# Expert logits summed on VectorE, ranks placed two batches back, and SyncE's transfers for the next batch in another order

## The chip, the cores and the metric

The kernel runs on one core of one Trainium2 chip. The metric is the device time of one execution in microseconds (us), as the median of several runs. The input is 32 batches of 100 tokens of width 128, with a context of 1,444 rows for each batch.

## The reference, cut to what matters

```python
x = x + cross_attention(layernorm(x), ctx)      # 16 heads of 8; 32 x 100 queries, 32 x 1444 keys
# then the mixture of experts on y = layernorm(x), 8 experts, 128 -> 512 -> 128
logits = y @ centroids.T                        # (3200, 8)
assign = argmax(logits, axis=-1)                # the first of equal maxima
disp   = y of the token                         # for the chosen expert alone
xn     = (disp - mean) * rsqrt(var + 1e-5) * ln_g[e] + ln_b[e]
out    = x + disp + relu(xn @ W1[e] + b1[e]) @ W2[e] + b2[e]
```

## The kernel before, in words

The work has two stages. **Stage one** goes through the 32 batches: attention of a batch, then the residual, the layer norm and the choice of the expert for its 100 rows, which are then written to a table in HBM (`y_dram`), each row to the next free place of its expert's region. **Stage two** goes through 32 tiles of 128 rows of that table, each tile with one expert's weights.

TensorE's order of work in stage one is written out by hand. A batch has 16 units of scores and weighted values. `batch` (in the tensor block) goes through them in pairs: the scores of the two units that come two later (L1178, 24 small bf16 matmuls; each unit's exponentials are one ScalarE instruction, L569), then a **job** for the even slot, then the weighing of two units (L1217, shown as 24 float32 matmul passes), then a job for the odd slot. `SLOT` says which job lies in which of the 16 slots. `JOBS` is their order in a batch: K0, K1, K2 project the next batch's keys in three chunks (L1108), V0, V1, V2 its values (L1127; V2 belongs to the batch itself), OT, OX and O turn the last batch's output and multiply it by `wo` (L1141, L1154, L1134), Q projects the queries (L1119). R0, R1 and R2 are the choice of expert for the rows of the batch before: R0 (slot 9) transposes the normalized rows `y_s` (L1159), R1 (slot 13) multiplies them by the centroids into eight logits a row (L1164), R2 (slot 15) multiplies the one-hot choice by a triangular matrix and a matrix of ones (L1170, L1171), which gives each row's rank among the rows of its expert and the batch's counts.

All jobs share one PSUM bank, `AUX_BANK`. A job's matmul waits until VectorE has read the one before (`aux_free`), and VectorE waits for the matmul (`aux_ps`). TensorE's other work goes on between jobs, but TensorE takes its instructions in order: a job whose bank is not yet free holds up all that follows.

VectorE's order is `batch` in the vector block, one straight list: split K0 into bf16 parts (cast L683, subtract L692, cast L699), normalize the output (L736 to L739), copy it with the next queries (`take_both`, L753), copy V2 (L713, L718, and a one-element memset, L722, that frees the bank), residual (L760), K1 with the row norm inside (L768, L773, L776), the statistics of a later batch's queries (L635), copy V0, `y_variance` (L780), `query_variance` (L640), copy R0's result to `yT` (`take_yT`, L790), split K2, `query_norm` (L646), `y_norm` (L785), copy V1, bias (L653), `choose` (five small instructions, L796 to L801, from the maximum to `onehot`), split the queries (L669 to L673), `place_rows` (L806, L807), copy the attention's output (L726), `pick_rows` (L813 to L815, which ends with the rows' addresses `slot_i`). A `Chain` is a semaphore by which an instruction waits for the one before it on the same engine.

GpSimd makes the third bf16 part of each key chunk (L315), the inverse deviations (L334 and L336, L345 and L347, L328 and L330: an addition and a power each), the sum of the rows for the table (L343), and the indirect DMA of the rows (`store_rows`, L359), which waits for `slot_i`. SyncE issues the DMAs in one list (`batch` in its block): chunk 2 of the next context once V2's matmuls have read the old one (L436), six terms of the query operand for the first half of the heads' tiles (L458), six of the key operand (L453), the activations (L462), chunks 0 and 1 of the context after next behind V0 and V1 (L436), then the second halves of both operands (L458, L443) after the batch's last scores.

Kinds of batch: "first" is batch 0, "middle" batches 1 to 29, "late" 30, "last" 31 (no keys, no queries), and "after" what is left for the rows of batch 31. After that the counts become a table of tiles (L953 to L973). The empty places of each region are filled with padding rows by eight DMAs (`store_pads`, L519), whose start waits for the counts through batch 29 (`t_pad`, L935), since later rows overwrite the padding.

Of the kernel before, what the change touches and what calls it, by code (L numbers as in the profile page):

```python
# [22 lines left out]
ALU = mybir.AluOpType  # L23
ACT = mybir.ActivationFunctionType
AX = mybir.AxisListType
# [36 lines left out]
def by_side(wT):  # L62

    new = wT.copy()
    for h in range(H):
# [13 lines left out]
JOBS = ["K0", "OT", "OX", "V2", "O", "K1", "V0", "R0", "K2", "V1", "R1", "Q", "R2"]  # L79
SLOT = {"K0": 0, "OT": 2, "OX": 3, "T": 3, "V2": 4, "O": 5, "K1": 6, "V0": 8, "R0": 9, "K2": 10, "V1": 12, "R1": 13,  # L80
        "Q": 14, "R2": 15}
# [11 lines left out]
    "again": ["T", "Q", "O", "R0", "R1", "R2"],  # L93
}
FIRST_JOB, BASE = {}, 0
for _kind, _batches in (("before", 1), ("first", 1), ("middle", B - 3), ("late", 1), ("last", 1),
                        ("after", 1), ("again", B)):
    FIRST_JOB[_kind], BASE = BASE, BASE + _batches * len(KINDS[_kind])


def job(b, name, kind):

    at = FIRST_JOB[kind] + KINDS[kind].index(name)
    if kind == "middle":
        return (b - 1) * len(JOBS) + at
# [21 lines left out]
def build(nc, x, ctxT, wqT, wkT, wvT, woT, bo, centT, pack, w2, b2, ident, rank, headmask, lower, ids, first_row,  # L127
          prefix, tile_row, pad_row, out):
    with ExitStack() as stack:
# [11 lines left out]
        cent_s = sb("cent_s", [D, E])  # L141
# [23 lines left out]
        x1_s, y_s, yT = sb("x1_s", [N, D]), sb("y_s", [N, D]), sb("yT", [D, N])  # L165
# [18 lines left out]
        class Carver:  # L184
# [4 lines left out]
            def __call__(self, shape, dt=F32):  # L189
# [10 lines left out]
                if len(names) > 1:  # L200
# [34 lines left out]
                  ("wo", wo_s[:, :], woT), ("cent", cent_s[:, :], centT), ("lower", lower_s[:, :, :], lower),  # L235
# [26 lines left out]
        r_chain, r_var_in, r_std, r_norm, r_hot, r_slot, r_id, p_chain, rp_chain = sems(  # L262
            "r_chain r_var_in r_std r_norm r_hot r_slot r_id p_chain rp_chain")
# [15 lines left out]
        X_STEPS, R_STEPS, Q_STEPS, O_STEPS = 2, 8, 2, 3  # L279
        block = stack.enter_context(nc.Block())  # L280

        class Chain:


            def __init__(self, eng, s, i, per):
                self.eng, self.s, self.i, self.per, self.n = eng, s, i, per, 0

            def __call__(self, ins):
                self.n += 1
                assert self.n <= self.per  # L290
                ins.then_inc(self.s, 1)
                self.eng.wait_ge(self.s, self.i * self.per + self.n)

        @block.gpsimd
        def _(pool):
# [66 lines left out]
            def batch(b, other, rows_before, ahead):  # L362
# [11 lines left out]
                if rows_before is not None:  # L374
                    store_rows(b - 1, b - 1, other)
# [1081 lines left out]
```

## Time and profile before

| | |
|---|---|
| median of 3 runs | 887.73 us (887.1 to 887.74) |
| the profiled execution | 887.99 us |
| its span in the trace | 886.2 us |
| stage one | to about 802 us |
| stage two, with the change-over | about 802 to 886 us |
| busy over the span | PE 846.7, ACT 609.5, PEld 560.8, DVE 534.7, POOL 278.8 us |

PE is TensorE's matmuls, PEld its weight loads, DVE VectorE, ACT ScalarE, POOL GpSimd, SPq SyncE's queue. Busy times say how much an engine had to do, not what the time hangs on; matmuls are pipelined and their ends are modelled. The sum to be made is one against the profiled execution; the 1.8 us between its span and its time lie outside the trace. In a timeline, a row is a start, a length, an engine, a line, an operation, what it writes and reads, and a count; in brackets stands the idle time just before it and who ended it. Consecutive starts on TensorE say what a piece of work costs better than lengths do, since the lengths overlap.

### The profile page before, as it was taken

What the parts mean: (1) busy time and instruction counts of PE and PEld (TensorE: products, weight loads), DVE (VectorE), ACT (ScalarE), POOL (GpSimd) and SP (SyncE); (2) the same over time, 40 slices, a digit from 0 to 9 for tenths busy, and PEclk for the clock granted to TensorE, in tenths of its full rate; (3) what the DMA queues carried; (4) which work ended last, traced back from release to release, by engine and by line L of the source; (5) the groups of instructions that cost most, each with busy time, mean ns of one, the idle gap of its engine ahead of it and who ended that gap; (6) DMA issues with size and microseconds to landing.
All of it is one profiled execution on the core that took longest, in us unless ns stands there. A gap on an engine that the chain in (4) does not pass through costs nothing.

```text
span 886.2 us, 38786 instructions
## 1 busy us (share of the span) xinstructions
PE 846.7 (96%) x14361; PEld 560.8 (63%) x14362; DVE 534.7 (60%) x1670; ACT 609.5 (69%) x642; POOL 278.8 (31%) x492
## 2 busy tenths in 40 slices
PE   7999999999999999999999999999999999976995
PEld 4556666666666666666666666666666666644995
DVE  6446666666666666666666666666666666534553
ACT  1667777777777777777777777777777777751553
POOL 3223223332233333222333223332322333212543
PEclk8899999999999999999999999999999999987998
DMA  7556566665566665566666556666566666784882
GB/s 174 115 131 149 129 149 151 144 153 133 135 143 151 140 142 135 140 133 151 146 149 146 134 134 150 148 144 139 133 137 141 151 142 152 192 202 119 224 235 86
DMA packets 146029, 130.78 MB, mean 148 GB/s; under 512 B 67072, under 2 KB 131659, under 8 KB 145994
## 3 DMA queue, kind: packets, MB, share of 16 engines
q1 hardware_dynamic: 141330, 124.71, 60.5%
q0 software_dynamic: 3136, 5.08, 2.2%
q10 hardware_dynamic: 1528, 0.56, 0.3%
q8 instruction: 19, 0.31, 0.2%
q14 instruction: 16, 0.13, 0.1%
HBM read 41.24 MB, written 8.68 MB: 56 GB/s over the span
## 4 chain that ended last, share of the span: by engine, by line
PE 72%; DVE 12%; issue 8%; DMA 2%; SPq 2%; DVEq 1%; ACT 1%; POOL 0%; ACTq 0%; POOLq 0%
PE ps L1217 21%; PE ps L1178 16%; PE ps L1108 10%; PE ps L1127 8%; PE ps L1367 3%; PE ps L1381 3%; DVE arena L692 3%; PE ps L1141 2%; DMA arena<-arena 2%; PE ps L1134 2%; DVE arena L699 1%; PE ps L1119 1%; DVE arena L713 1%; DVE y_stats L776 1%; SPq L458 1%
## 5 line engine op out<-in xcount | busy, mean ns | idle before, releaser
L569 ACT ACTIVATE arena<-ps 128x1200 f32<-128x1200 f32 x512 | 571.5, 1169 | 213.2 <-PE ps L1178 213.0
L1217 PE MATMUL ps<-arena 128*17 128x200 f32 x6144 | 311.7, 335 | 0.0
L1217 PEld LDWEIGHTS ps<-arena 128*17 128x17 f32 x6144 | 154.5, 97 | 143.6 <-issue 79.0
L1178 PE MATMUL ps<-arena 64*128 64x100 bf16 x6144 | 194.2, 206 | 4.8 <-DMA arena<-arena 2.9
L1178 PEld LDWEIGHTS ps<-arena 64*128 64x128 bf16 x6144 | 154.8, 94 | 52.9 <-issue 24.1
L315 POOL TENSOR_TENSOR arena<-arena 128x512 bf16<-128x512 f32 (+1 forms) x96 | 108.4, 1129 | 111.3 <-DVE arena L699 111.2
L683 DVE CAST arena<-ps 128x512 bf16<-128x512 f32 (+1 forms) x96 | 63.3, 659 | 88.1 <-PE ps L1108 86.3
L1127 PE MATMUL ps<-wv_s,arena 128*128 128x128 f32 (+1 forms) x768 | 115.0, 289 | 0.0
L1108 PE MATMUL ps<-arena,wk_s 128*128 128x512 f32 (+1 forms) x192 | 105.7, 634 | 0.5 <-DMA arena<-in_ctxT 0.5
L713 DVE COPY arena<-ps 128x512 f32<-128x512 f32 (+1 forms) x96 | 62.0, 646 | 66.1 <-PE ps L1127 58.9
L1127 PEld LDWEIGHTS ps<-wv_s,arena 128*128 128x128 f32 (+1 forms) x768 | 91.0, 185 | 12.3 <-issue 0.7
L359 POOL DMA_INDIRECT y_dram<-row,slot_i x32 | 34.0, 1061 | 200.1 <-DVE slot_i L815 192.4
L608 ACT ACTIVATE arena<-ps,arena 128x128 f32<-128x128 f32 x128 | 36.5, 368 | 49.7 <-PE ps L1367 48.9
L334 POOL TENSOR_TENSOR r_var<-r_mv,eps_s 100x1 f32<-100x1 f32 x32 | 6.1, 191 | 197.2 <-DVE r_mv L768 197.2
L692 DVE TENSOR_TENSOR arena<-ps,arena 128x512 f32<-128x512 f32 (+1 forms) x96 | 63.3, 659 | 5.9
L417 POOL DMA_INDIRECT out_x<-arena x32 | 31.1, 972 | 42.6 <-DVE arena L1071 40.0
L699 DVE CAST arena<-arena 128x512 bf16<-128x512 f32 (+1 forms) x96 | 39.9, 416 | 3.2
L1108 PEld LDWEIGHTS ps<-arena,wk_s 128*128 128x128 f32 x192 | 29.6, 193 | 9.9 <-issue 1.7
L1367 PE MATMUL ps<-arena 128*128 128x128 f32 x256 | 34.1, 276 | 1.3 <-DVE arena L1058 1.2
L1381 PE MATMUL ps<-w_s,arena 128*128 x256 | 34.4, 277 | 0.0
L1367 PEld LDWEIGHTS ps<-arena 128*128 128x128 f32 x256 | 31.1, 192 | 2.3 <-DVE arena L1058 2.0
L1381 PEld LDWEIGHTS ps<-w_s,arena 128*128 128x128 f32 x256 | 31.2, 192 | 0.7 <-issue 0.4
(118 smaller groups left out, 646.2 us busy)
## 6 DMA issues: line engine op xcount, KB each, us to landing
arena<-arena SPq DMA_DIRECT2D x192, 192.0 KB, 3.7
arena<-arena SPq DMA_DIRECT2D x192, 169.0 KB
arena<-in_ctxT SPq DMA_DIRECT2D x64, 256.0 KB, 3.5
arena<-arena SPq DMA_DIRECT2D x380, 25.0 KB, 1.9
arena<-in_pack SPq DMA_DIRECT2D x32, 259.0 KB, 3.3
arena<-in_ctxT SPq DMA_DIRECT2D x32, 210.0 KB, 2.4
arena<-y_dram SPq DMA_DIRECT2D x32, 128.5 KB, 3.0
y_dram<-pad_s SPq DMA_DIRECT2D x8, 385.5 KB, 8.0
```

Of the source, the lines that this page charges most:

```text
L315: nc.gpsimd.tensor_tensor(kparts[par][:, 2, m0:m0 + mn], krest[j][:, 0:mn], kparts[par][:, 1, m0:m0 + mn], ALU.subtract).then_inc(k_split, 1)
L569: nc.scalar.activation(probs[u % PSLOTS], ps[:, r:r + UB, 0:4 * N], ACT.Exp, scale=SCALE)\
L683: nc.vector.tensor_copy(kparts[par][:, 0, m0:m0 + mn], ps[:, bank, 0:mn]).then_inc(k_steps, 1)
L692: nc.vector.tensor_tensor(krest[j][:, 0:mn], ps[:, bank, 0:mn], kparts[par][:, 0, m0:m0 + mn], ALU.subtract)\
L699: nc.vector.tensor_copy(kparts[par][:, 1, m0:m0 + mn], krest[j][:, 0:mn]).then_inc(k_steps, 1)
L713: ins = nc.vector.tensor_copy(va[:, t0:t0 + whole, :, 0:VW - 1], ps[:, bank, 0:whole * D].rearrange("m (t p d) -> m t p d", t=whole, p=HP) ...
L1108: nc.tensor.matmul(ps[:, bank, 0:mn], wk_s[:, :], ctx_s[:, m0:m0 + mn], start=True, stop=True)\
L1127: last = nc.tensor.matmul(ps[0:mn, bank, k * D:(k + 1) * D], ctx_s[:, t * P:t * P + mn], wv_s[:, :], start=True, stop=True)
L1178: return nc.tensor.matmul(ps[:, bank, c * N:(c + 1) * N], ks[t // HT][rows, j, t % HT * P:(t % HT + 1) * P], qs[t // HT][rows, j, :], star ...
L1217: last = nc.tensor.matmul(ps[q:q + VW, O_BANK, c:c + 2 * N], va[:, t, p, :], probs[u % PSLOTS][:, k, i * 2 * N:(i + 1) * 2 * N], start=(t ...
L1367: ins = nc.tensor.matmul(ps[:, HIDDEN[j % 2] + c // 2, (c % 2) * P:(c % 2 + 1) * P], w[:, c * P:(c + 1) * P], f_x[j % 2], start=True, stop ...
L1381: last = nc.tensor.matmul(o, f_h[j % 2][:, c, :], w[:, c * D:(c + 1) * D], start=(c == 0), stop=(c == FC - 1))
```

## The change

The change has three parts. **Logits.** R0 and R1 go from TensorE, with the copy `yT` and the centroids' transposed layout. The centroids are loaded as (100, 8, 128), the same in each row. VectorE multiplies each row, repeated eight times, by them (`centroid_products`, 100 x 1024 float32, where `take_yT` was) and sums over the 128 (`add_products`, a reduction of 100 x 8 x 128 to 100 x 8). **Ranks two batches back.** In a middle batch b, the products are those of rows b - 1, but the sum (just before the copy of V2), `choose` (just after the products) and R2 are those of rows b - 2, and GpSimd stores the rows of b - 2. Batch 1 gets a kind of its own without R2. The batches at the end catch up: "late" does the sum and `choose` of batch 29's rows after its `pick_rows`, "last" places them in a new slot-0 job R3 and batch 30's rows in R4 at slot 15. **SyncE.** The first half of the query operand goes ahead of the wait for V2 and chunk 2 of the context; the second half goes ahead of the wait for V1 and chunk 1.

```diff
-JOBS = ["K0", "OT", "OX", "V2", "O", "K1", "V0", "R0", "K2", "V1", "R1", "Q", "R2"]
+JOBS = ["K0", "OT", "OX", "V2", "O", "K1", "V0", "K2", "V1", "Q", "R2"]
+SLOT = {... "R2": 15, ... "R3": 0, "R4": 15}
...
+    "second": [n for n in JOBS if n != "R2"],
     "middle": JOBS,
     "late": [n for n in JOBS if n != "Q"],
-    "last": [n for n in JOBS if n[0] in "OR" or n == "V2"],
-    "after": ["OT", "OX", "O", "R0", "R1", "R2"],
+    "last": ["R3", "OT", "OX", "V2", "O", "R4"],
+    "after": ["OT", "OX", "O", "R2"],
...
-        cent_s = sb("cent_s", [D, E])
+        cent_s = sb("cent_s", [N, E, D])
...
                 last_part(b + 1, other, 2)
-                if rows_before is not None:
-                    store_rows(b - 1, b - 1, other)
+                if stores:
+                    store_rows(b - 2, b - 2, 1 - other)
...
             def batch(b, other, kind, more=True):
-                sp.wait_ge(aux_ps, job(b, "V2", kind) + 1)
-                context(b + 1, 2)
                 sp.wait_ge(q_split, b + 2)
                 for side in range(SIDES):
                     sp.wait_ge(sc_ps[side], b * UNITS + (2 * UNITS + UNITS // 2))
                 query_operand(b + 1, other, 0)
+                sp.wait_ge(aux_ps, job(b, "V2", kind) + 1)
+                context(b + 1, 2)
                 first_key_operand(b + 1, other)
...
                     context(b + 2, 0)
-                    sp.wait_ge(aux_ps, job(b, "V1", kind) + 1)
-                    context(b + 2, 1)
                 for side in range(SIDES):
                     sp.wait_ge(sc_ps[side], (b + 3) * UNITS)
                 query_operand(b + 1, other, 1)
+                if kind != "late":
+                    sp.wait_ge(aux_ps, job(b, "V1", kind) + 1)
+                    context(b + 2, 1)
                 key_operand(b + 1, other, 1)
...
-            def take_yT(n):
-                dve.wait_ge(aux_ps, n + 1)
-                nc.vector.tensor_copy(yT[:, :], ps[:, AUX_BANK, 0:N]).then_inc(aux_free, 1)
+            def centroid_products(link):
+                link.count(nc.vector.tensor_tensor(y_cent[:, :, :], y_s[:, :].unsqueeze(1).to_broadcast([N, E, D]),
+                                                   cent_s[:, :, :], ALU.mult))
+            def add_products(b):
+                link = Chain(dve, sum_chain, b, C_STEPS)
+                dve.wait_ge(r_chain, b * R_STEPS + R_STEPS)
+                link(nc.vector.tensor_reduce(logit[:, :], y_cent[:, :, :], AX.X, ALU.add))
+                return link
+            def choose(link):
+                link(nc.vector.tensor_reduce(lmax[:, :], logit[:, :], AX.X, ALU.max))
+                link(nc.vector.tensor_scalar(leq[:, :], logit[:, :], lmax[:, :], None, ALU.is_equal))
                 ...
             def batch(b, par, kind, ahead=True):
+                if kind == "last":
+                    slink = place_rows(b - 2, job(b, "R3", kind))
+                    nc.vector.tensor_copy(t_pad[:, :], run[0:1, :]).then_inc(pad_ready, 1)
+                    pick_rows(par, slink)
                 ...
+                if placed:
+                    clink = add_products(b - 2)
                 take_values(b, 2, job(b, "V2", kind))
                 ...
                 if previous:
-                    take_yT(job(b, "R0", kind))
+                    centroid_products(rlink)
+                if placed:
+                    choose(clink)
                 if keys:
                     split_keys(b + 1, other, 2, job(b, "K2", kind))
                 ...
-                if previous:
-                    choose(b - 1, rlink, job(b, "R1", kind))
                 if queries:
                     split_queries(b + 2, par, job(b, "Q", kind))
-                if previous:
-                    place_rows(rlink, job(b, "R2", kind))
+                if kind == "last":
+                    choose(add_products(b - 1))
+                if placed:
+                    slink = place_rows(b - 2, job(b, "R2", kind))
+                if kind == "last":
+                    slink = place_rows(b - 1, job(b, "R4", kind))
                 copy_out(b)
-                if previous:
-                    pick_rows(other, rlink)
+                if placed:
+                    pick_rows(par, slink)
+                if kind == "last":
+                    pick_rows(other, slink)
+                if kind == "late":
+                    choose(add_products(b - 1))
```

## Rows read from the trace of the kernel before

**Rows 1.** Busy time by stretch: start and end, length, each engine, clock, DMA share, GB/s
```profile
400.00:423.93 23.93, 23.72 (x436) 15.25 (x431) 15.46 (x49) 17.86 (x17) 7.53 (x15) 1.00 0.63 145
```
**Rows 2.** Timeline of TensorE: start, length, engine, line, operation, count, idle before
```profile
405.44 1.21 PE L1217 MATMUL ps<-arena 128*17 128x200 f32 x24
406.58 0.34 PE L1164 MATMUL ps<-cent_s,yT 128*100 128x8 f32 x2
406.85 0.73 PE L1178 MATMUL ps<-arena 64*128 64x100 bf16 x24
...
423.25 1.22 PE L1217 MATMUL ps<-arena 128*17 128x200 f32 x24
424.64 0.30 PE L1159 MATMUL ps<-ident_s,y_s 100*128 100x100 f32 x1 [0.17 <-DVE credit L722]
424.88 0.73 PE L1178 MATMUL ps<-arena 64*128 64x100 bf16 x24
425.54 0.97 PE L1108 MATMUL ps<-arena,wk_s 128*128 128x420 f32 x2
...
428.27 1.16 PE L1127 MATMUL ps<-wv_s,arena 128*128 128x128 f32 x8
```
**Rows 3.** Timeline of VectorE, from V0's copy to the split of K2
```profile
423.78 0.69 DVE L713 COPY arena<-ps 128x512 f32<-128x512 f32 x1 [0.22 <-DVE x_stats L635]
...
424.61 0.15 DVE L640 BATCH_NORM_AGGREGATE x_mv<-x_stats 100x2 f32<-100x6 f32 x1
...
426.55 0.59 DVE L683 CAST arena<-ps 128x420 bf16<-128x420 f32 x1 [1.31 <-PE ps L1108]
```
**Rows 4.** Groups by line: VectorE's multiplication and reduction of 256 elements; busy, mean ns
```profile
L966 DVE TENSOR_TENSOR t_ge<-t_ge,t_skip 1x256 f32<-1x256 f32 x1 | 0.4, 414 | 0.0
L968 DVE TENSOR_REDUCE t_row<-t_ge 1x32 f32<-1x256 f32 x1 | 0.4, 408 | 0.0
```
**Rows 5.** Timeline of VectorE: first and last of the choice's five, and K2's subtraction
```profile
403.25 0.59 DVE L692 TENSOR_TENSOR arena<-ps,arena 128x420 f32<-128x420 f32 x1
...
406.96 0.17 DVE L796 TENSOR_REDUCE lmax<-ps 100x1 f32<-100x8 f32 x1 [0.31 <-PE ps L1164]
...
407.82 0.23 DVE L801 TENSOR_SCALAR onehot<-rank_s,lfirst 100x8 f32<-100x8 f32 x1
```
**Rows 6.** Timeline of VectorE, the copy of V2
```profile
417.20 0.56 DVE L713 COPY arena<-ps 128x384 f32<-128x384 f32 x1 [1.50 <-PE ps L1127]
```
**Rows 7.** Timeline of GpSimd, the rows' variance in a middle batch
```profile
424.77 0.19 POOL L345 TENSOR_TENSOR y_var<-y_mv,eps_s 100x1 f32<-100x1 f32 x1 [0.63 <-DVE y_mv L780]
425.04 0.55 POOL L347 TENSOR_TENSOR y_rstd<-y_var,half_s 100x1 f32<-100x1 f32 x1
```
**Rows 8.** The same kinds of GpSimd work with VectorE beside them, after the last batch
```profile
800.36 0.46 POOL L343 TENSOR_TENSOR row<-x_s,y_s 100x128 f32<-100x128 f32 x1
...
801.04 0.57 POOL L347 TENSOR_TENSOR y_rstd<-y_var,half_s 100x1 f32<-100x1 f32 x1
```
**Rows 9.** VectorE at the same time
```profile
799.27 0.24 DVE L790 COPY yT<-ps 128x100 f32<-128x100 f32 x1
...
800.11 0.17 DVE L796 TENSOR_REDUCE lmax<-ps 100x1 f32<-100x8 f32 x1 [0.51 <-PE ps L1164]
...
800.57 0.29 DVE L799 TENSOR_TENSOR lrank<-leq,rank_s 100x8 f32<-100x8 f32 x1
...
801.09 0.23 DVE L801 TENSOR_SCALAR onehot<-rank_s,lfirst 100x8 f32<-100x8 f32 x1
```
**Rows 10.** Who waited for DMAs: in total, times, longest us
```profile
PE ps L1178 <- DMA arena<-arena: 2.9, 3, 1.6
```
**Rows 11.** Timeline of SyncE's queue, the query's terms for the first half
```profile
417.86 3.74 SPq L458 DMA_DIRECT2D arena<-arena  x6
```
**Rows 12.** The end of "late" and the start of "last": VectorE
```profile
772.13 0.15 DVE L815 CAST slot_i<-slot_f 100x1 int32<-100x1 f32 x1
```
**Rows 13.** The start of "last": TensorE, scores of its units 4 and 5
```profile
773.12 1.10 PE L1178 MATMUL ps<-arena 64*128 64x100 bf16 x24
```

More of the change, by code:

```diff
@@ L88 @@
     "first": ["K0", "T", "V2", "K1", "V0", "K2", "V1", "Q"],
+    "second": [n for n in JOBS if n != "R2"],
     "middle": JOBS,
     "late": [n for n in JOBS if n != "Q"],
-    "last": [n for n in JOBS if n[0] in "OR" or n == "V2"],
-    "after": ["OT", "OX", "O", "R0", "R1", "R2"],
-    "again": ["T", "Q", "O", "R0", "R1", "R2"],
+    "last": ["R3", "OT", "OX", "V2", "O", "R4"],
+    "after": ["OT", "OX", "O", "R2"],
+    "again": ["T", "Q", "O", "R2"],
 }
 FIRST_JOB, BASE = {}, 0
-for _kind, _batches in (("before", 1), ("first", 1), ("middle", B - 3), ("late", 1), ("last", 1),
+for _kind, _batches in (("before", 1), ("first", 1), ("second", 1), ("middle", B - 4), ("late", 1), ("last", 1),
                         ("after", 1), ("again", B)):
@@ L360, in store_rows, with batch @@
                                              rows[par][:, :], None).then_inc(row_stored[par], 16)
-            def batch(b, other, rows_before, ahead):
+            def batch(b, other, rows_before, ahead, stores=True):
                 last_part(b + 1, other, 0)
@@ L942, in _ @@
             raise_flag()
-            take_yT(job(B, "R0", "after"))
+            centroid_products(rlink)
             y_variance()
-            choose(B - 1, rlink, job(B, "R1", "after"))
+            choose(add_products(B - 1))
             y_norm(B - 1, 1)
-            place_rows(rlink, job(B, "R2", "after"))
-            pick_rows(1, rlink)
+            slink = place_rows(B - 1, job(B, "R2", "after"))
+            pick_rows(1, slink)
             def expert_table(turn):
@@ L1240, in beside @@
                             turn_out(b - 1, n)
-                        elif name == "OX" and kind == "middle":
+                        elif name == "OX" and kind in ("second", "middle"):
                             turn_both(b + 2, n)
@@ L1284, in _ @@
             batch(0, "first")
-            for name in ("wo", "cent", "lower"):
+            for name in ("wo", "lower"):
                 pe.wait_ge(loaded[name], 16)
-            with pe.Fori(1, B - 2) as b:
+            batch(1, "second")
+            with pe.Fori(2, B - 2) as b:
                 batch(b, "middle")
@@ L1295, in _ @@
             nc.tensor.transpose(ps[0:1, 0, 0:N], ok_col[:, :], ident_s[0:N, 0:N]).then_inc(ok_ps, 1)
-            rowsT(B - 1, job(B, "R0", "after"))
-            logits(job(B, "R1", "after"))
             ranks(B - 1, job(B, "R2", "after"))
```

89 lines of the change are left out of this document (42 added, 47 removed).

## The prediction

> **What bounds the kernel now.** I read the busy time by stretch first. In a middle batch of 23.93 us TensorE is busy 23.72 at full granted clock, ScalarE 17.86, VectorE 15.46 [rows 1]. So stage one goes by TensorE, and a TensorE instruction that disappears is worth its slot, as long as the next job doesn't have to wait for its bank. Next comes TensorE's timeline, read by its starts [rows 2]. A weighing of two units with nothing behind it takes 406.58 - 405.44 = 1.14 us. R1 costs 406.85 - 406.58 = 0.27. With R0 the step from the weighing at 423.25 to the scores at 424.88 takes 1.63, so R0 costs 0.49, of which 0.17 is a wait for the bank. The last view is VectorE's timeline beside it [rows 3], because the change moves work there: between V0's copy (423.78) and K2's cast (426.55) VectorE has only 1.31 us idle, and K2's cast starts as soon as K2's matmuls are done, 1.01 us after their start.
>
> **TensorE's side, a middle batch.** R0 and R1 go: -0.49 and -0.27, that is -0.76 us. K2 then starts at 425.54 - 0.49 = 425.05 and V1 is due at 428.27 - 0.49 = 427.78 [rows 2]. The question is whether the bank is free by then.
>
> **VectorE's side, the same batch.** Out goes the copy `yT`, in comes the product, then the five of `choose`, and only then K2's cast.
> - The product has 1024 elements. 256 take 414 ns, the reduction of 256 takes 408 [rows 4], one of 8 takes 170 [rows 5]: a slope of 0.96 ns an element, so 0.41 + 768 x 0.96 ns = 1.15 us at least. At most it is four times the 256-element instruction, 1.64. I take 1.2, near the slope, as a start-up isn't paid four times. The Trainium skill, "VectorE: DVE Perf Modes", section on the TRN2 errata, gives (N + 151)/0.96 ns for a float32 tensor_tensor; by it the product takes 1.22 us.
> - It waits for nothing new and starts just behind `query_variance`, at about 424.70 (424.61 plus most of its 0.15) [rows 3]. It ends at 425.9.
> - `choose` runs 0.86 us from the start of its first to the start of its last, and the next instruction can follow 0.2 later: 1.07 us [rows 5]. K2's cast thus starts at 426.97 in place of 426.55, though K2 itself is ready at 426.06. VectorE is now late by 0.9.
> - The cast takes 0.59 [rows 3], 0.04 for the wait behind it, the subtraction 0.59 [rows 5]. R0 started 0.17 after the end of V0's copy, with a one-element memset of 0.06 and its issue between; behind K2's subtraction there is none, so I take 0.06. V1 starts at 428.25.
>
> So V1 starts 0.02 earlier than before, not 0.49: **R0's gain is eaten by VectorE's path** and TensorE stands still for 0.47 us ahead of V1. R1's 0.27 is kept, since after V1 only the copy and the bias come and Q is 2.9 us away. That gives -0.29. Two charges against it. The sum over the products (1.2 us by the same slope) goes into the 1.50 us idle ahead of V2's copy [rows 6]. It fits, but a wait on a register and one on its own chain now stand right before that copy; the gap of 0.22 before V0's copy is such a pair of waits [rows 3]. V2's copy comes 0.07 later, and nothing covers that: O waits for the bank it frees. If the sum took 1.64 us it would be 0.4. Second, contention with GpSimd: 0.06, see below. Middle batch: -0.29 + 0.13 = **-0.16 us, times 28 = -4.5 us**.
>
> **GpSimd beside it.** `y_var` starts at 424.77 and the power at 425.04 [rows 7], just where the product now runs. After the last batch there is a sample of both: the multiplication L799 took 0.29 instead of 0.17 us while GpSimd's 128-element addition ran (800.36 to 800.82), and ended with it; `onehot` took its normal 0.23 while GpSimd's power ran (801.04 to 801.61) [rows 8, 9]. So an addition blocks, a power for most of its length doesn't. The product starts 0.07 before `y_var` and should win, and GpSimd's four small instructions move back by 1.1 us; their results are needed only behind K2's split, from 428.5 on, so that costs nothing. Between the small ones of `choose` and these I take 0.06.
>
> The Trainium skill, "SBUF — State Buffer", section "Who interferes with whom", says that a VectorE instruction with two SBUF inputs and a GpSimd one that reads SBUF exclude each other for a whole instruction, the first to issue winning. L799 agrees; `onehot` beside the power doesn't. By that rule the multiplication and the comparison in `choose` would each stand behind a power; the price is in the third rival.
>
> **SyncE.** In all, scores waited for operand DMAs 2.9 us, in 3 places, 1.6 at most [rows 10]: in steady state these transfers are hidden, and issuing them sooner earns nothing. What is moved back: chunk 2 of the context comes behind six issues of 3.74 us [rows 11] that can start some 1.8 earlier, so about 2 us later, still 2 us ahead of K2; chunk 1 likewise, needed half a batch on. The one place where it can pay is the wait of 1.6 us at the end of batch 0. There the key operand goes out about 1.2 us earlier, but the centroids are now 400 KB instead of 4, and K2 may wait for chunk 2: -0.8 (0 to -1.6, or +0.8 if chunk 2 is late).
>
> **Batch 1** has no R2 and no `choose`. VectorE isn't late, so all of R0 and R1 is kept, and R2, four small matmuls against R1's two, is an estimated 0.5: -1.3.
>
> **"Late" and "last".** In "late" the sum and `choose` of batch 29's rows stand behind `pick_rows`, which ended at 772.28 [rows 12]. They add 1.2 + 0.04 + 0.86 + 0.23, some 2.4 us with waits: `onehot` at 774.7, less 0.4 that "late" itself gains, 774.3. R3 stands in slot 0 of "last" and TensorE can't pass it. After it come R3's 0.5 and the weighing's 1.14, so the scores of units 4 and 5 start at about 775.9 where they started at 773.12 [rows 13]. They then no longer wait for ScalarE (0.4). Both batches together: +2.3. Padding starts later by as much; it ended well before the row stores that wait for it, so nothing more.
>
> **"After".** `yT` at 799.27 to the maximum at 800.11 [rows 9] was TensorE's way to the logits. Now a product starts at about 799.34, and a sum follows it: 799.34 + 1.22 + 1.22 with two waits of 0.04 is 801.86. On the only chain there is: +1.7.
>
> **Sum**: -4.5 - 0.8 - 1.3 + 2.3 + 1.7 = -2.6 us. The profiled execution took 887.99, so 885.4; the median of the runs is 0.26 lower, so **885.1**, 0.3% faster. A measurement of this kernel can tell about 0.2% from no change, 1.8 us here. Stage two is not touched.
>
> **The rivals.**
> 1. *The gain is kept whole* (chance 0.07). If VectorE got the product and `choose` done before K2's cast was due, a batch would save 0.76: 28 x 0.6 us better than the forecast, about 868. Against it: 2.2 us of work for a gap of 1.31 plus the 0.42 us that the bank used to be free ahead of V1. Only overlap of the two that no row shows could do it.
> 2. *No change* (0.25). The same mechanism with charges up to 0.1 higher: V2's copy late by 0.15 or so, or TensorE 0.06 slower to restart after its new stall. Then a batch gains under 0.1 and the ends give it back: 886 to 889.5.
> 3. *Slower, by the port that VectorE and GpSimd share* (0.26). If `y_var` gets in first, the product starts at 424.96 instead of 424.70, and K2's cast, the bank and V1 all come 0.26 later; nothing absorbs it. A batch then costs 0.10 more than before: 885.1 + 28 x 0.26 = 892.4. It decides from 0.10 us a batch up, where the whole is even with 887.7. For it: the margin is 0.07 us. Against: VectorE's queue has no wait there, GpSimd's has one. By the page's rule, with the two powers (0.55 each, [rows 7]) blocking, it is about 0.6 a batch: 902. I give that variant 0.05 of the 0.26.
> 4. *The faster case, as forecast* has the rest, 0.42; with the first rival, faster is 0.49.
>
> That the edit doesn't do what it says I leave out: R0 and R1 are gone from TensorE's list.
>
> **How the numbers follow.** 885.1 is the likeliest case. Its own range, with the product at 1.15 to 1.25 us, V2's copy late by 0 to 0.12 and the start between 0 and -1.6, is 881 to 888. The first rival (0.07) is left out below. Above, the range takes in the third with the product behind `y_var` and leaves out its variant by the page's rule and a product of 1.64 us (28 x 0.44 = +12). 880.5 to 893.5. Faster by over 0.2% 0.49, within 0.2% 0.25, slower 0.26.
>
> **What would show it.** Right: a middle batch of about 23.77 us; V1's matmuls with some 0.4 us of TensorE idle ahead of them, released by VectorE; K2's cast right behind `onehot`, 1.9 us after K2's start; the product at 1.2 us and not stretched; GpSimd's `y_var` about a microsecond later after `y_mv`; R3 with 2 to 3 us of idle TensorE; about 2.5 us between the last `y_s` and the maximum. Wrong: V1 without a wait (rival 1), a product well over 1.25 us or stretched small ones in `choose` (rival 3), a wait of TensorE for chunk 2 ahead of K2 in every batch, or O waiting longer than a tenth.

## The result, and the profile after

The changed kernel takes **880.69 us** (median of 4 runs, 880.17 to 882.11) against 887.41 (4 runs, 885.5 to 887.74) for the kernel before: a ratio of 0.9919, 95% interval 0.9902 to 0.9937. That is 0.8% faster; 0.3% was forecast. The profiled execution took 882.11 us, its span is 880.3, so it is 5.9 us shorter than the one of before. The engines' busy times on the page of the changed kernel:

```profile
PE 831.7 (94%) x14265; PEld 548.8 (62%) x14266; DVE 592.8 (67%) x1702; ACT 609.4 (69%) x642; POOL 310.0 (35%) x492
```

TensorE lost 15 us of work and 96 matmuls, VectorE gained 58 us. GpSimd does nothing new and shows 31 us more, nearly all of it in one addition (`y_var`, below). The starts of the jobs OT (one a batch), of the first matmul of stage two, and the end say where the 5.9 us lie:

| stretch, by starts on TensorE | before | after | difference | forecast |
|---|---|---|---|---|
| start to OT of batch 1 | 52.17 | 50.31 | -1.86 | -0.8 |
| OT of batch 1 to 2 | 24.06 | 23.50 | -0.56 | -1.3 |
| OT of 2 to 30 (28 batches) | 673.87 | 662.40 | -11.47 | -4.5 |
| OT of 30 to "after" | 42.34 | 46.93 | +4.59 | +2.3 |
| "after" to the first tile | 20.52 | 22.88 | +2.36 | +1.7 |
| stage two | 73.24 | 74.28 | +1.04 | 0 |

Each of the two big terms was too small by a factor of two or more, and they partly cancel. Two stretches are compared from the start of one Q job to the next, busy time by stretch, columns as in [rows 1]; first the changed kernel, then the one before:

```profile
399.09:422.91 23.82, 23.37 (x432) 14.90 (x428) 17.18 (x49) 17.87 (x17) 8.52 (x14) 1.00 0.68 144
422.91:446.34 23.43, 23.25 (x432) 14.89 (x428) 17.16 (x49) 17.87 (x17) 8.52 (x14) 1.00 0.68 146
```

```profile
407.51:431.45 23.94, 23.77 (x436) 15.28 (x432) 15.47 (x49) 17.88 (x17) 7.55 (x14) 1.00 0.62 141
431.45:455.64 24.19, 23.89 (x434) 15.25 (x432) 15.45 (x49) 17.87 (x17) 7.56 (x14) 1.00 0.63 142
```

The loop's body holds two batches, and they take different times in both kernels. The prediction had looked at one only, the shorter [rows 1]. The pair goes from 48.13 to 47.25 us, so a batch takes 0.44 less in the mean, not 0.16. The two can't be matched by their length. The stretch that ends with the Q of an even batch is the shorter one before (23.94) and the longer one after (23.82); that of an odd batch goes from 24.19 to 23.43. In part this is only where Q lies within its batch: from OT to OT the even batches go from 24.05 to 23.69 and the odd ones from 24.06 to 23.55.

TensorE's timeline, K2 and V1 of two neighbouring batches of the changed kernel:

```profile
416.88 0.97 PE L1143 MATMUL ps<-arena,wk_s 128*128 128x420 f32 x2
...
420.02 1.16 PE L1162 MATMUL ps<-wv_s,arena 128*128 128x128 f32 x8 [0.34 <-DVE arena L704]
...
440.47 0.97 PE L1143 MATMUL ps<-arena,wk_s 128*128 128x420 f32 x2
...
443.44 1.16 PE L1162 MATMUL ps<-wv_s,arena 128*128 128x128 f32 x8 [0.17 <-DVE arena L704]
```

The stall ahead of V1 is there, released by VectorE's subtraction, but it is 0.34 and 0.17 us, where 0.47 was forecast. By the starts, V1 follows K2 by 3.14 and 2.97 us where it was 2.73 before [rows 2], so the stall costs 0.41 and 0.24. The table of who waited for whom gives it 29 times (us in total, times, longest):

```profile
PE ps L1162 <- DVE arena L704: 8.4, 29, 0.6
```

VectorE in the first of the two batches, the answer to [rows 3] (L725 copies V0, L652 is `query_variance`, L802 the product, L814 to L818 `choose`, L695 K2's cast):

```profile
415.74 0.69 DVE L725 COPY arena<-ps 128x512 f32<-128x512 f32 x1 [0.35 <-DVE x_stats L647]
...
416.57 0.15 DVE L652 BATCH_NORM_AGGREGATE x_mv<-x_stats 100x2 f32<-100x6 f32 x1
416.63 1.19 DVE L802 TENSOR_TENSOR y_cent<-y_s,cent_s 100x1024 f32<-100x1024 f32 x1
417.74 0.15 DVE L814 TENSOR_REDUCE lmax<-logit 100x1 f32<-100x8 f32 x1
...
418.20 0.17 DVE L816 TENSOR_TENSOR lrank<-leq,rank_s 100x8 f32<-100x8 f32 x1
...
418.61 0.23 DVE L818 TENSOR_SCALAR onehot<-rank_s,lfirst 100x8 f32<-100x8 f32 x1
418.75 0.59 DVE L695 CAST arena<-ps 128x420 bf16<-128x420 f32 x1
419.37 0.59 DVE L704 TENSOR_TENSOR arena<-ps,arena 128x420 f32<-128x420 f32 x1
```

The order and the durations are those of the prediction. What differs are the seams: the first of `choose` starts 1.11 us after the product's start, before the product's shown end (1.2 forecast), and K2's cast 0.14 after the start of `onehot` (0.2 forecast). From the product's start to the cast it is 2.12 us, forecast 2.27. GpSimd at the same time, the answer to [rows 7]:

```profile
416.73 1.15 POOL L353 TENSOR_TENSOR y_var<-y_mv,eps_s 100x1 f32<-100x1 f32 x1 [0.77 <-DVE y_mv L792]
417.96 0.55 POOL L355 TENSOR_TENSOR y_rstd<-y_var,half_s 100x1 f32<-100x1 f32 x1
```

`y_var` starts 0.10 behind the product and takes 1.15 us in place of 0.19: it is held until the product is done, and the product isn't stretched. It doesn't start about a microsecond later, as was forecast; it takes about a microsecond longer. And around V2, the answer to [rows 6]:

```profile
431.01 1.21 DVE L809 TENSOR_REDUCE logit<-y_cent 100x8 f32<-100x1024 f32 x1
432.60 0.56 DVE L725 COPY arena<-ps 128x384 f32<-128x384 f32 x1 [0.38 <-PE ps L1162]
```

The sum is over 0.38 us before V2 is ready, and the copy waits for TensorE, not for the waits before it: no charge. O starts 5.25 and 5.13 us after OT in neighbouring batches; in the kernel before it is 5.12 and 5.24.

**The end of stage one.** VectorE and then TensorE around R3 (L1195 is its first matmuls, L1242 the weighing):

```profile
757.37 1.21 DVE L809 TENSOR_REDUCE logit<-y_cent 100x8 f32<-100x1024 f32 x1
...
759.48 0.23 DVE L818 TENSOR_SCALAR onehot<-rank_s,lfirst 100x8 f32<-100x8 f32 x1
```

```profile
755.92 1.21 PE L1203 MATMUL ps<-arena 64*128 64x100 bf16 x24
759.85 0.47 PE L1195 MATMUL ps<-onehot,lower_s 100*100 100x8 f32 x2 [2.73 <-DVE onehot L818]
...
760.59 2.20 PE L1242 MATMUL ps<-arena 128*17 128x200 f32 x24
```

The wait, 2.73 us, is inside the 2 to 3 that the prediction named. Not foreseen is what follows: the same 24 passes that take 1.21 take 2.20. The busy time by stretch has the granted clock in the third column from the right:

```profile
756.00:760.00 4.00, 1.13 (x25) 0.85 (x26) 3.37 (x12) 2.77 (x3) 1.06 (x1) 0.92 0.94 186
760.00:764.00 4.00, 4.00 (x53) 2.54 (x54) 0.87 (x6) 0.32 (x1) 0.00 (x0) 0.50 1.02 258
764.00:768.00 4.00, 4.00 (x57) 2.48 (x57) 1.14 (x5) 2.42 (x3) 1.47 (x4) 0.73 1.07 345
```

TensorE was busy 1.13 of 4 us, and then its granted clock is 0.50, the lower of its two levels (1.2 GHz), for 4 us and partly in the next 4.

After the last batch, VectorE, the answer to [rows 9]:

```profile
788.11 0.35 DVE L785 TENSOR_SCALAR y_s<-x_s,r_mv,r_rstd 100x128 f32<-100x128 f32 x1 [0.60 <-POOL r_rstd L344]
...
789.18 1.20 DVE L802 TENSOR_TENSOR y_cent<-y_s,cent_s 100x1024 f32<-100x1024 f32 x1
...
790.41 1.22 DVE L809 TENSOR_REDUCE logit<-y_cent 100x8 f32<-100x1024 f32 x1
791.67 0.16 DVE L814 TENSOR_REDUCE lmax<-logit 100x1 f32<-100x8 f32 x1
```

The maximum starts 3.21 us after the end of `y_s` (788.46); before it was 800.11 [rows 9] with `y_s` ended at 798.56, so 1.55: +1.66, as forecast.

### The profile page after: what moved, and what is told of

It is laid out like the page before. It is cut to its first block, busy times and chain, and to the rows that moved or that the text cites. A ratio compares the mean times of both kernels' runs of the same rounds, so it can differ in the third digit from the quotient of the medians.

```text
span 880.3 us, 38324 instructions
## 1 busy us (share of the span) xinstructions
PE 831.7 (94%) x14265; PEld 548.8 (62%) x14266; DVE 592.8 (67%) x1702; ACT 609.4 (69%) x642; POOL 310.0 (35%) x492
## 4 chain that ended last, share of the span: by engine, by line
PE 63%; DVE 23%; issue 9%; DMA 1%; DVEq 1%; SPq 1%; POOL 1%; ACT 1%; ACTq 0%; POOLq 0%
PE ps L1242 19%; PE ps L1203 12%; PE ps L1162 8%; PE ps L1143 7%; DVE arena L704 4%; DVE y_cent L802 4%; PE ps L1387 3%; PE ps L1401 3%; DVE arena L695 3%; PE ps L1176 2%; PE ps L1169 2%; DVE arena L725 1%; DVE y_s L785 1%; PE ps L1154 1%; DVE arena L711 1%
## 5 line engine op out<-in xcount | busy, mean ns | idle before, releaser
L1242 PE MATMUL ps<-arena 128*17 128x200 f32 x6144 | 312.8, 337 | 0.9 <-issue 0.9
L1242 PEld LDWEIGHTS ps<-arena 128*17 128x17 f32 x6144 | 155.0, 97 | 145.4 <-issue 81.4
L323 POOL TENSOR_TENSOR arena<-arena 128x512 bf16<-128x512 f32 (+1 forms) x96 | 108.5, 1130 | 92.4 <-DVE arena L711 92.2
L695 DVE CAST arena<-ps 128x512 bf16<-128x512 f32 (+1 forms) x96 | 63.1, 657 | 49.4 <-PE ps L1143 47.3
L725 DVE COPY arena<-ps 128x512 f32<-128x512 f32 (+1 forms) x96 | 61.7, 643 | 29.4 <-PE ps L1162 19.3
L353 POOL TENSOR_TENSOR y_var<-y_mv,eps_s 100x1 f32<-100x1 f32 x32 | 35.5, 1109 | 22.4 <-DVE y_mv L792 22.3
L809 DVE TENSOR_REDUCE logit<-y_cent 100x8 f32<-100x1024 f32 x32 | 38.7, 1209 | 0.0
L802 DVE TENSOR_TENSOR y_cent<-y_s,cent_s 100x1024 f32<-100x1024 f32 x32 | 38.2, 1193 | 0.0
```

What stands on the lines that cost most here:

```text
L323: nc.gpsimd.tensor_tensor(kparts[par][:, 2, m0:m0 + mn], krest[j][:, 0:mn], kparts[par][:, 1, m0:m0 + mn], ALU.subtract).then_inc(k_split, 1)
L695: nc.vector.tensor_copy(kparts[par][:, 0, m0:m0 + mn], ps[:, bank, 0:mn]).then_inc(k_steps, 1)
L725: ins = nc.vector.tensor_copy(va[:, t0:t0 + whole, :, 0:VW - 1], ps[:, bank, 0:whole * D].rearrange("m (t p d) -> m t p d", t=whole, p=HP) ...
L802: link.count(nc.vector.tensor_tensor(y_cent[:, :, :], y_s[:, :].unsqueeze(1).to_broadcast([N, E, D]), cent_s[:, :, :], ALU.mult))
L1242: last = nc.tensor.matmul(ps[q:q + VW, O_BANK, c:c + 2 * N], va[:, t, p, :], probs[u % PSLOTS][:, k, i * 2 * N:(i + 1) * 2 * N], start=(t ...
```

## The experiments

The times, and the mean interval of a middle batch (half the interval between Q jobs two batches apart, at about 400 us):

| kernel | us (runs) | ratio to before, 95% interval | middle batch |
|---|---|---|---|
| before | 887.41 (4) | 1 | 24.06 |
| changed | 880.69 (4) | 0.9919 (0.9902 to 0.9937) | 23.63 |
| SyncE's old order in the changed kernel | 883.17 (8) | 0.9947 (0.9925 to 0.997) | 23.63 |
| SyncE's new order alone | 887.15 (12) | 0.9986 (0.9968 to 1.0003) | 24.07 |
| `choose` behind the bias | 871.09 (6) | 0.9809 (0.9781 to 0.9837) | 23.30 |
| "late" earlier | 876.81 (6) | 0.9873 (0.9845 to 0.99) | 23.63 |
| both moves | 867.46 (5) | 0.9768 (0.9741 to 0.9796) | 23.30 |
| product and sum cut short | 870.45 (4) | 0.9771 (0.9736 to 0.9805) | 23.29 |
| product twice | 922.09 (4) | 1.0373 (1.0334 to 1.0413) | 24.82 |
| ranks one batch back | 893.06 (10) | 1.0047 (1.003 to 1.0065) | 24.17 |
| `y_var` ahead of the product | 892.34 (11) | 1.0048 (1.0028 to 1.0068) | 23.98 |

Each ratio is against the kernel before on the same chip, whose own median lay between 887.41 and 889.18.

**1 and 2. SyncE's order by itself.** Experiment 1 is the old order in the changed kernel, experiment 2 the new one in the kernel before. The diff is cut and is that of experiment 1; chunk 1 of the context moves back ahead of the second half of the query operand too, and experiment 2 is the reverse:

```diff
+                sp.wait_ge(aux_ps, job(b, "V2", kind) + 1)
+                context(b + 1, 2)
                 sp.wait_ge(q_split, b + 2)
 ...
                 query_operand(b + 1, other, 0)
-                sp.wait_ge(aux_ps, job(b, "V2", kind) + 1)
-                context(b + 1, 2)
                 first_key_operand(b + 1, other)
```

> The changed kernel with SyncE's order of before; the rest stays. My theory: the transfers are hidden in the middle batches, so a pair of them stays at 47.25 us (23.82 + 23.43) within 0.05, and only the wait for the key operand ahead of batch 1 comes back (0.86 to about 1.6 us): the kernel is 0.7 to 1.7 us slower than the changed one, 881.5 to 882.5. Rival, the order of transfers carries a part of the gain in every batch: a pair of batches is longer by 0.2 us or more and the kernel 3 us or more slower than the changed one, 884 or above.

> The kernel before with SyncE's new order alone. My theory: 0.5 to 1.7 us faster than before (886 to 887), all of it ahead of batch 1, and a pair of middle batches stays at 48.12 us. Rival: the pair gets shorter by 0.2 us or more, 884.5 or below.

The middle batch stays at 23.63 with the old order, and at 24.07 with the new one alone: in steady state the order does nothing. At the end of batch 0 TensorE waited for the operands:

```profile
44.00 0.73 PE L1203 MATMUL ps<-arena 64*128 64x100 bf16 x24 [0.86 <-DMA arena<-arena]
```

That is 0.86 in the changed kernel, 1.57 in the one before, 1.81 with the old order in the changed kernel and 0.60 with the new one alone. So the order is worth 0.95 us in the changed kernel and 0.97 in the one before, once. Alone, its interval includes no change. Experiment 1 came out at 883.17, above the 881.5 to 882.5 that were expected; its interval overlaps that of the changed kernel, so what is shown is the 0.95 us of the trace. The wait itself began at 43.14, 44.27, 42.44 and 43.52 us in the same four executions, in no relation to the order: the rest of the 1.86 in the first row of the table isn't SyncE's.

**3. Who holds V1's bank.** The prediction said that R0's gain is eaten since `choose` stands ahead of K2's split. Here `choose` alone moves behind the copy of V1 and the bias:

```diff
-                if placed:
-                    choose(clink)
                 if keys:
                     split_keys(b + 1, other, 2, job(b, "K2", kind))
 ...
                     add_bias(b + 3, b + 3, xlink)
+                if placed:
+                    choose(clink)
```

> The changed kernel with the five instructions of the choice moved behind the bias, after V1's copy, where they stood before the change. My theory: VectorE's path from K1 to V1 binds, and the wait of TensorE ahead of V1 (0.34 and 0.17 us, 0.43 and 0.27 by the starts) goes, while the ranks' slot stays free of waits. 28 batches x 0.35 us = 9.8 us faster than the changed kernel, about 871. Rival, the wait ahead of V1 only moves, to Q or to the ranks, because VectorE is now busy there: less than 3 us faster, 878 or above.

VectorE and TensorE in this kernel:

```profile
412.99 1.19 DVE L802 TENSOR_TENSOR y_cent<-y_s,cent_s 100x1024 f32<-100x1024 f32 x1
414.24 0.60 DVE L695 CAST arena<-ps 128x420 bf16<-128x420 f32 x1
```

```profile
413.23 0.97 PE L1143 MATMUL ps<-arena,wk_s 128*128 128x420 f32 x2
...
415.97 1.16 PE L1162 MATMUL ps<-wv_s,arena 128*128 128x128 f32 x8
```

K2's cast now starts when K2 ends (414.20), and V1 starts without any wait. No other wait took its place: a batch takes 23.30, 0.76 less than before, exactly the R0 and R1 of the prediction's first step. The kernel is 1.9% faster than the kernel before.

**4 and 5. The end.** In "late" the sum and four of `choose` go ahead of `place_rows`, and only `onehot`, which would overwrite what `pick_rows` still reads, stays behind it. Then this together with experiment 3:

```diff
+                if kind == "late":
+                    choose(add_products(b - 1), False)
                 if placed:
                     slink = place_rows(b - 2, job(b, "R2", kind))
 ...
                 if kind == "late":
-                    choose(add_products(b - 1))
+                    mark_choice()
```

> The changed kernel, but in the batch before the last the sum and four of the five instructions of the choice for batch 29's rows stand ahead of the ranks' copy, where VectorE was idle for 2.6 us; only the one-hot stays behind the picking of rows. My theory: TensorE's wait ahead of the new ranks job at the start of the last batch falls from 2.7 to about 0.5 us, and its clock is not halved in the 5 us behind it, which cost another 1 to 1.5 us: 3.3 us faster than the changed kernel, about 877.4. Rival, the last batch hangs on ScalarE, and the wait is absorbed: under 1 us faster. Rival 2, the wait counts but the clock doesn't: 2.1 us faster.

> The changed kernel with both moves: the choice behind the bias, and in the batch before the last the sum and four of the five instructions of the choice ahead of the ranks' copy. My theory: the two act in different places, so the gains add: 880.7 - 9.6 - 3.9 = about 867. Rival, the choice behind the bias makes VectorE late in the batch before the last, so that the early sum holds up the ranks there and half of the second gain is lost: 869 or above.

TensorE around R3 with "late" earlier, and the clock there:

```profile
758.25 0.31 PE L1202 MATMUL ps<-onehot,lower_s 100*100 100x8 f32 x2 [0.68 <-DVE onehot L823]
...
758.66 1.21 PE L1249 MATMUL ps<-arena 128*17 128x200 f32 x24
```

```profile
760.00:764.00 4.00, 4.00 (x83) 2.90 (x77) 1.14 (x5) 3.09 (x3) 1.28 (x4) 1.00 1.03 264
```

The wait is 0.68 in place of 2.73, the clock stays at 1.00, and the 24 passes take 1.21. From the start of R3 to that of OT it is now 2.22 us (758.25 to 760.47) in place of 3.99 (759.85 to 763.84). So the stall's 2.05 us brought another 1.8 with it, in the work behind it. The two together are 3.8 us, and the median is 3.9 below that of the changed kernel, more than the 2.1 that a stall without the clock would have given. Both moves together give **867.46 us**, 2.3% under the kernel before, the fastest of all.

**6 and 7. VectorE's work made shorter and longer.** The product and the sum over 16 of the 128 columns (what is left out is 7/8 of each logit, so the rows go to other experts), and the product done twice:

```diff
-y_cent[:, :, :], y_s[:, :].unsqueeze(1).to_broadcast([N, E, D]), cent_s[:, :, :]
+y_cent[:, :, 0:16], y_s[:, 0:16].unsqueeze(1).to_broadcast([N, E, 16]), cent_s[:, :, 0:16]
```

> The changed kernel with the product and the sum over the first 16 of the 128 columns alone, so that each takes about 0.3 us in place of 1.2; it leaves out the rest of the logits, so rows go to other experts than the reference's. The choice stays ahead of K2's split. My theory: the product's length is what makes VectorE late, so the wait ahead of V1 goes (K2's cast is again released by K2's matmuls) and a pair of middle batches is 46.6 us as with the choice moved; the serial end is 1.8 us shorter and the wait at the start of the last batch 0.9: 867 to 869. Rival, the lateness comes from waits and contention of the small instructions, which stay: the wait ahead of V1 is still over 0.1 us and the kernel above 874.

> The changed kernel with the product made twice, one after the other. My theory: VectorE's path from K1 to V1 sets the middle batch, so each of the 28 is longer by the whole of 1.15 us, and batch 1 by 1.2: 33 us more, about 914. Rival, the path has slack of its own or the delay is made up behind V1: less than 25 us more, below 905.

Short, the batch takes 23.29, that of experiment 3, and the wait ahead of V1 is gone, with `choose` where it was. Either will do, then: `choose` out of the way, or a short product. The time came out above what was expected, 870.45 against 867 to 869. TensorE's wait ahead of R3 was 1.79 us and not 0.9, and the granted clock behind it fell to 0.50. The profiled execution also has a 2.1 us idle stretch of TensorE in the last batch that nothing released, as that of experiment 5 has (2.0). With the product twice:

```profile
393.23:417.92 24.69, 23.25 (x432) 14.88 (x429) 18.37 (x50) 17.88 (x17) 9.54 (x14) 1.00 0.64 139
417.92:442.86 24.94, 23.38 (x433) 14.87 (x429) 18.37 (x50) 17.88 (x17) 9.55 (x14) 1.00 0.65 137
```

A batch is 1.19 longer than in the changed kernel, for 1.19 us more of VectorE: in the changed kernel VectorE's path sets the batch one for one. In all it took 922 where 914 was expected. Batches 28 and 29, which the expectation had counted as middle ones, lie outside VectorE's loop and paid more than once: 27.03 and 26.61 us, against 24.20 and 23.83. TensorE in batch 28, and the clock there:

```profile
738.23 2.07 PE L1164 MATMUL ps<-wv_s,arena 128*128 128x128 f32 x8 [1.88 <-DVE arena L704]
```

```profile
738.00:740.00 2.00, 1.77 (x8) 1.77 (x8) 1.73 (x4) 0.49 (x1) 1.14 (x2) 0.55 0.20 38
```

The wait ahead of V1 is 1.88 us here and 1.43 to 1.47 in the loop, where the clock stays at 1.00. Behind it the clock falls, and from V1 to Q it takes 4.47 us in place of 2.89. So the batch pays 1.25 for the wait and 1.58 for the clock. In batch 29 (a wait of 1.70) and in "late" (1.69) the same happens; that is some 4.7 us of the 8 that were missed.

**8. One batch back.** VectorE's product, SyncE's new order, but the ranks of the batch before, as they were; sum and `choose` stand behind the bias, the first place at which they aren't in the way of V1:

```diff
-                if placed:
-                    choose(clink)
 ...
                     add_bias(b + 3, b + 3, xlink)
+                if previous:
+                    choose(add_products(b - 1))
```

> Logits by VectorE and SyncE's new order, but the sum, the choice and the ranks are those of the rows one batch back, as before the change: the product where it is in the changed kernel, the sum and the choice behind the bias; no job at the start of the last batch. My theory: the 2.3 us of sum and choice make the queries' copy late by 1.0 and hold the ranks' matmuls up by 0.7 to 0.8 us in each batch, so a pair is 48 us as before the change, and the kernel comes to 885 to 889: the two batches' distance is what makes VectorE's logits pay. Rival, VectorE has room there and the distance matters only a little: 876 or below.

```profile
409.09 0.34 PE L1181 MATMUL ps<-onehot,lower_s 100*100 100x8 f32 x2 [0.82 <-DVE qrest L680]
```

The ranks waited 0.82 us, 28 times (22.6 us), for the queries' split, which now stands behind 2.37 us of sum and `choose`. The kernel is 0.5% slower than the kernel before; at 893.06 it is also above the 885 to 889 that were expected. The same work on the same engine loses or wins by what stands in line behind it. At this place, the only one that was tried at a distance of one batch, the logits on VectorE don't pay; the distance of two batches takes the sum out of the line ahead of the ranks.

**9. The third rival's point.** The product waits until `y_var` is written:

```diff
                 if previous:
+                    if kind == "middle":
+                        dve.wait_ge(yp_chain, b)
                     centroid_products(rlink)
```

> The changed kernel, where in a middle batch the product of VectorE waits until GpSimd's addition y_var has been written, so that the addition gets in first and not the product. That is the point from which the third rival decides. In the changed kernel the addition issued 0.07 us after the product and took 1.15 us (it ended with the product), 0.19 where nothing stands beside it. Behind the addition GpSimd's power (0.55) and the product wait for the same event. Theory A (the rival's first form; a power hardly holds VectorE up, as it didn't hold up onehot): the product starts 0.2 to 0.4 us later and takes 1.19, the wait ahead of V1 grows by as much, a middle batch costs 0.3 more, and the kernel takes about 880.7 + 28 x 0.3 = 889, 887.5 to 892: the gain is gone. Theory B (the rival's second form; an instruction with two operands in SBUF and a GpSimd one exclude each other whole): if the power gets in first, the product starts or ends 0.8 later and the kernel takes about 903; if the product gets in first, the power is the one that shows about 1.5 us and the time is that of A.

VectorE's product, and GpSimd beside it:

```profile
422.00 1.23 DVE L802 TENSOR_TENSOR y_cent<-y_s,cent_s 100x1024 f32<-100x1024 f32 x1 [0.24 <-POOL y_var L353]
```

```profile
421.77 0.19 POOL L353 TENSOR_TENSOR y_var<-y_mv,eps_s 100x1 f32<-100x1 f32 x1 [0.77 <-DVE y_mv L792]
422.04 1.59 POOL L355 TENSOR_TENSOR y_rstd<-y_var,half_s 100x1 f32<-100x1 f32 x1
```

The product starts 1.22 us after the start of V0's copy (420.78) in place of 0.89, V1 waits 0.68 in place of 0.34, and a batch takes 0.35 more. The product got in 0.04 us ahead of the power, and the power is the one that was held, 1.59 in place of 0.55. That is the time of theory A, but it doesn't decide between the theories: with the product in first, theory B had the same power and the same time. 28 x 0.35 is +9.8; the two profiled executions differ by 9.9 in span, the medians by 11.7, and 892.34 is just above the 887.5 to 892 that were expected. The kernel is slower than the kernel before by 0.5%. So the third rival was a live one: 0.3 us in the order of two instructions turn the sign.

## Why the prediction was right or wrong

**Right, and shown.** TensorE loses 0.76 us a batch (experiment 3). `choose` ahead of K2's split makes VectorE late, V1 waits for it, and R1's share is kept: from V1 to Q it takes 2.89 us in place of 3.18. The product takes 1.19 (1.2 was taken, the slope said 1.15). The product gets in ahead of `y_var`. SyncE's order earns nothing in a middle batch. The stall of R3 is 2.73 us. The chain after the last batch is +1.66; the sign that was named for it, 2.5 us between the last `y_s` and the maximum, was misread from the prediction's own times, which give 2.5 from the product's start (2.49 measured) and 3.3 from the end of `y_s` (3.21 measured).

**The middle batch, -0.16 where it is -0.44, is the term that failed** (-4.5 us in all where the trace has -11.5). The mechanism was right and the sizes off, each to the same side. Of the 0.28 us:
- The two charges of +0.07 (V2's copy) and +0.06 (GpSimd), taken without a row that showed them at these places, are zero: 0.13. The copy had 0.38 us of idle before it. In `choose` every instruction took its usual time, and `lrank` took 0.17 within GpSimd's power.
- From the product's start to K2's cast it is 2.12 and not 2.27: 0.15. Here an instruction of VectorE that doesn't wait for the one before it starts 0.08 or 0.09 before the other's shown end; the step added whole durations and took 0.2 behind `onehot`, where it is 0.14. Smaller differences nearly cancel: V0's copy comes 0.13 later in one of two batches, and the product 0.03 sooner behind it.

0.28 us is little in one batch, but VectorE's path sets the batch one for one (experiment 7), so each hundredth counts 28 times. That the prediction was made from one of two alternating batches, 23.94 and not 24.06 in the mean, moved its starting point but not the difference. Of the 11.5 us the 26 batches in VectorE's loop have 11.2, and batches 28 and 29 only 0.25 together: there `y_s` takes 1.25 us, and V1 waits 0.63 and 0.45.

**"Late" and "last", +2.3 where it is +4.6.** The wait was sized rightly and priced at its own length. The clock behind it wasn't in the sum; experiment 4 gives the two together, 1.8 us for the clock. Up to the OT of batch 31 the stretch is 3.58 longer (27.63 in place of 24.05). The other 1.01 us lie behind it, in a piece that took 17.5 to 21.0 us in the experiments without relation to the edit.

**Batch 1, -1.3 where it is -0.56.** Two terms failed. The first is R2's 0.5, which isn't saved at all. TensorE behind Q (70.64) in the kernel before, then behind Q (68.16) in the changed one:

```profile
72.17 0.34 PE L1170 MATMUL ps<-onehot,lower_s 100*100 100x8 f32 x2
...
72.63 0.81 PE L1178 MATMUL ps<-arena 64*128 64x100 bf16 x24
73.37 1.13 PE L1108 MATMUL ps<-arena,wk_s 128*128 128x512 f32 x2
```

```profile
69.71 0.53 PE L1203 MATMUL ps<-arena 64*128 64x100 bf16 x12
70.43 0.53 PE L1203 MATMUL ps<-arena 64*128 64x100 bf16 x12 [0.19 <-ACT arena L581]
70.89 1.12 PE L1143 MATMUL ps<-arena,wk_s 128*128 128x512 f32 x2
```

R2 took 0.46 us from start to start. Without it the scores come sooner, and their second half waits for ScalarE's exponentials: from Q to K0 it is 2.73 us in both kernels. The second term is K2. Batch 1 lies outside the loop, and there VectorE's `y_s` meets GpSimd's third part of the key chunk. VectorE, then GpSimd, then TensorE:

```profile
59.67 1.25 DVE L785 TENSOR_SCALAR y_s<-x_s,r_mv,r_rstd 100x128 f32<-100x128 f32 x1
```

```profile
59.68 1.17 POOL L323 TENSOR_TENSOR arena<-arena 128x512 bf16<-128x512 f32 x1
```

```profile
62.57 0.94 PE L1143 MATMUL ps<-arena,wk_s 128*128 128x420 f32 x2 [0.25 <-DVE credit L734]
```

`r_rstd` took 0.79 in place of 0.57 and ended after the cast, `y_s` came so late that it met L323 and took 1.25 instead of 0.33, and K2 waited 0.25: from O to K2 it is 0.18 shorter, not 0.49. Both kernels have `y_s` at 1.25 also in batches outside the loop near the end. No run here removed it, so that `y_s` is the cause of that wait is read from the order of the rows.

**Batch 0, -0.8 where it is -1.86**: the wait for operands is 0.71 shorter, as forecast; the rest lies ahead of that wait, whose beginning differed by up to 1.8 us among the two kernels and experiments 1 and 2, without relation to SyncE's order.

**"After", +1.7 where it is +2.36.** The logits are as forecast, +1.66. Up to `y_s` the stretch is 0.8 shorter (5.32 us from OT in place of 6.12), behind the maximum 0.3 longer, and the last piece, TensorE's fills up to the first tile, took 8.1 us in place of 6.9. In that piece the granted clock is 0.50 in the first 5 us of the changed kernel and in the first 3 of the kernel before, and then it rises to 1.00. In the experiments the piece goes the same way: 6.7 us where the clock is 0.50 for 3 of them, 8.0 where it is for 5, and 10.4 where it is for 7 (experiment 8). So the 1.2 us are those of a clock that rose later; why it did stays open. So does the 1.04 us in stage two, where nothing was changed: it takes 73.2 to 75.2 us in the experiments.

**The rivals.** The first, the whole gain kept, had the right number: 0.76 a batch is what is to be had, but only once `choose` is moved or the product is short. The case of "no change" fell because its larger charges don't exist: V2's copy isn't late, and V1 starts 0.06 after the subtraction's end, as was taken. The third was decided by 0.10 us (0.07 had been read), and its price holds roughly: 0.35 a batch by experiment 9, which forces the order by a wait, where 0.26 was said. Its second form, with powers that hold VectorE up, isn't what the changed kernel shows: `lrank` took its usual 0.17 beside one.

The Trainium skill, "SBUF — State Buffer", section "Who interferes with whom", says that a VectorE instruction with two inputs in SBUF and a GpSimd one that reads it exclude each other whole, and that the first to issue wins. `y_var` at 1.15 and the power at 1.59 agree with it, both behind the product. `lrank`, two inputs in SBUF, started at 418.20 inside the power of 417.96 to 418.51 and took its usual 0.17: there the trace doesn't agree, and the measurement decides.

## What to carry to other kernels

Work that leaves the bounding engine is worth its time only if the engine that takes it doesn't hold up a buffer the first one needs: put the moved work behind the instruction that frees the buffer, not ahead of it (here 0.8% became 1.9% by moving five small instructions). When a step is taken apart to the hundredth and multiplied by 28, take the seams from starts to starts and charge nothing for a wait that another engine's idle time already covers. Where a software pipeline gets one stage longer, look at its drain: the last batch pays the stall, and then pays again if the clock falls behind it. And work that is taken off the bounding engine at one place may only uncover the next wait, as R2 in batch 1 did.

## What the runs showed of the hardware

- A stall of 2.73 us on TensorE was followed by a granted clock of 0.50 for some 4 us; one of 0.68 us at the same place was not. The second price, 1.8 us, was nearly that of the first. With the product twice, waits of 1.69 to 1.88 us ahead of V1 were followed by a fallen clock (0.55 in batch 28), and those of 1.43 to 1.47 (in the loop) and of 1.61 (in batch 2) were not.
- Of a GpSimd and a VectorE instruction that met here, one kept its time and the other was held to its end: `y_var` took 0.19 or 1.15 us, the power 0.55 or 1.59, behind the product at 1.19 and 1.23. `y_s` took 0.33 or 1.25, beside L323 at 1.17; its start is shown 0.01 us ahead of L323's, so the record doesn't say who came first. A power already under way held up neither `lrank` (0.17) nor, in [rows 8, 9], `onehot` (0.23).
- Two copies of one batch in a loop's body take 23.94 and 24.19 us from Q to Q in the kernel before, and 23.82 and 23.43 in the changed one (even, then odd batches). In both kernels the copy of V2, and with it O, comes 0.11 us later in one of the two, in the odd batches before and in the even ones after. In the even batches of the changed kernel VectorE's copy of V0 also comes 0.35 us after the end of what precedes it, not 0.22, and V1's stall is longer by as much, 0.34 against 0.17. Why it is one of the two stays open.
